# Softmax sums taken from the empty half of the values' stationary tile, in a fused vision-and-text block on one core

## What was changed

The values' stationary tile is filled with ones where it held zeros. The even head's tile then gives values in its first sixteen rows and sums in the other sixteen; the odd head's tile gives the reverse. The two are no longer accumulated but go to two banks, "B.even" and "B.odd". `b_sums` and its bank are gone. ScalarE takes the logarithm of both banks (through a scale and a bias of zero or one for each partition, so that rows of values become log 1 = 0) and copies the even values under a mask. VectorE adds the two logarithms, and adds the odd values to the even ones. A product with a permutation matrix (`b_swap`) brings the sums' logarithms to the sixteen partitions that hold the values; ScalarE takes exp of their negative, and VectorE multiplies. The order of steps on all engines, the banks' uses and the written-out drain are new.

```diff
-FIRST, LAST = -1, NG + 4
+FIRST, LAST = -2, NG + 4
...
-            def b_sums(g, k):
-                ps = use(g, "B.den") if k == 0 else banks[BANK_OF[g, "B.den"]]
-                for h in range(2):
-                    read(pe, g, f"B.shifted{k}.{h}")
-                for o in range(2):
-                    for r in range(4):
-                        src = pt[:, k, r, :].rearrange("p (c o t) -> p c o t", c=2, o=2)[:, :, o, :]
-                        mm = pe.matmul(ps[32 * r:32 * r + 32, 2 * k * S:(2 * k + 2) * S],
-                                       const("den", S)[:, 32 * o:32 * o + 32], src, start=(o == 0), stop=(o == 1),
-                                       skip_group_check=True)
-                if k == 1:
-                    done(mm, g, "B.den")
...
             def b_mix(g, k):
...
+                ps = (banks[BANK_OF[g, "B.even"]], banks[BANK_OF[g, "B.odd"]])
                 for c in (2 * k, 2 * k + 1):
                     t = slice(c * S, (c + 1) * S)
                     for o in range(2):
                         j = 2 * (c % 2) + o
                         for r in range(4):
                             v = vp2[:, c, r, :, :].rearrange("p a b -> p (a b)")[:, 32 * o:32 * o + 32]
-                            mm = pe.matmul(ps[32 * r:32 * r + 32, t], v, pt[:, k, r, j * S:(j + 1) * S],
-                                           start=(o == 0), stop=(o == 1), skip_group_check=True)
+                            mm = pe.matmul(ps[o][32 * r:32 * r + 32, t], v, pt[:, k, r, j * S:(j + 1) * S],
+                                           start=True, stop=True, skip_group_check=True)
+                        if c == 3 and o == 0:
+                            done(mm, g, "B.even")
                 if k == 1:
-                    done(mm, g, "B.o")
+                    done(mm, g, "B.odd")
+
+            def b_swap(g):
+                pe.wait_ge(s_both, g + 1)
+                product(g, "B.swap", swap_half[:], den_log[:, 0, :])
...
-            def sums_log(g):
-                ps = full(act, g, "B.den")
-                drain(act.activation(rden[:], ps[:, 0:N], ACT.Ln), g, "B.den")
+            def b_den_log(g, o):
+
+                ps = full(act, g, "B.odd" if o else "B.even")
+                if g:
+                    full(act, g - 1, "B.swap")
+                act.activation(den_log[:, o, :], ps[:, 0:N], ACT.Ln, bias=const("odd" if o else "even"),
+                               scale=const("even" if o else "odd")).then_inc(s_dlog[o], 1)
+
+            def b_numer_even(g):
+                ps = full(act, g, "B.even")
+                if g:
+                    read(act, g - 1, "B.odd")
+                drain(act.mul(numer[:, 0, :], ps[:, 0:N], const("even")), g, "B.even")
...
-            dve.memset(vp2[:], 0.0)
+            dve.memset(vp2[:], 1.0)
...
+            def b_log_sum(g):
+                for o in range(2):
+                    dve.wait_ge(s_dlog[o], g + 1)
+                dve.tensor_tensor(den_log[:, 0, :], den_log[:, 0, :], den_log[:, 1, :], ALU.add).then_inc(s_both, 1)
+
+            def b_numer(g):
+
+                ps = full(dve, g, "B.odd")
+                read(dve, g, "B.even")
+                dve.wait_ge(s_dlog[1], g + 1)
+                if g:
+                    dve.wait_ge(s_o2, g)
+                drain(dve.scalar_tensor_tensor(out=numer[:, 1, :], in0=ps[:, 0:N], scalar=const("odd"),
+                                               in1=numer[:, 0, :], op0=ALU.mult, op1=ALU.add), g, "B.odd")
+
             def b_divide(g):
-                dve.wait_ge(s_rden, g + 1)
-                ps = full(dve, g, "B.o")
-                drain(dve.tensor_tensor(o2[:], ps[:, 0:N], rden[:], ALU.mult), g, "B.o")
+                read(dve, g, "B.swap")
+                read(dve, g, "B.odd")
+                if g:
+                    full(dve, g - 1, "B.wo")
+                dve.tensor_tensor(o2[:], numer[:, 1, :], rden[:], ALU.mult).then_inc(s_o2, 1)
```

The head of TensorE's new turn (the rest of the orders is left out):

```diff
             for i in range(FIRST, STEADY):
-                at(a_scores, i - 1, 2)
-                at(b_sums, i - 3, 0)
-                at(b_sums, i - 3, 1)
...
                 at(b_mix, i - 3, 0)
                 at(b_mix, i - 3, 1)
...
                 at(a_q_imag, i)
                 at(a_q_real, i)
...
+                at(b_k, i - 2)
+                at(c_rank, i - 4)
+                at(b_swap, i - 3)
+                at(b_q, i - 2)
+                at(ahead, i + 1, 7, 8)
+                at(a_scores, i, 0, first=True)
+                at(a_mix, i - 1, 3)
+                at(ahead, i + 1, 8, 10)
+                at(b_wo, i - 3)
```

More of the change, by code:

```diff
@@ new lines @@
+    ("A.gate", "s3", NG - 1), ("B.even", "s1", NG - 3), ("B.odd", "s2", NG - 3), ("C.rank", "x", NG - 4),
+    ("B.q", "s0", NG - 2), ("B.swap", "x", NG - 3), ("B.k", "s3", NG - 2), ("A.yvar", "y", NG - 1),
+    ("B.wo", "s1", NG - 3), ("B.v", "x", NG - 2), ("B.scores1.0", "s0 s1", NG - 2), ("B.scores1.1", "s2 s3", NG - 2),
+    ("C.rows1", "y", NG - 3), ("B.max_t1", "y", NG - 2), ("B.scores0.0", "s0 s1", NG - 2),
+    ("B.scores0.1", "s2 s3", NG - 2), ("A.out", "z", NG - 1), ("C.rows0", "x", NG - 3), ("B.hrows", "y", NG - 2),
@@ new lines @@
+    ("B.shifted1.0", "s0 s1", NG - 2), ("B.shifted1.1", "s2 s3", NG - 2), ("B.max_t0", "x", NG - 2),
+    ("B.center", "z", NG - 1), ("B.shifted0.0", "s0 s1", NG - 2), ("B.shifted0.1", "s2 s3", NG - 2),
+    ("B.var", "x", NG - 1), ("B.even", "s3", NG - 2), ("B.odd", "s0", NG - 2), ("B.k", "s1", NG - 1),
+    ("B.v", "z", NG - 1), ("B.swap", "x", NG - 2), ("B.q", "s2", NG - 1), ("B.wo", "s3", NG - 2),
+    ("C.rank", "x", NG - 3), ("B.scores1.0", "s0 s1", NG - 1), ("B.scores1.1", "s2 s3", NG - 1),
@@ new lines @@
+    ("C.rows1", "x", NG - 2), ("C.rows0", "x", NG - 2), ("B.max_t1", "z", NG - 1), ("B.scores0.0", "s0 s1", NG - 1),
+    ("B.scores0.1", "s2 s3", NG - 1), ("B.shifted1.0", "s0 s1", NG - 1), ("B.shifted1.1", "s2 s3", NG - 1),
+    ("B.max_t0", "y", NG - 1), ("B.shifted0.0", "s0 s1", NG - 1), ("B.shifted0.1", "s2 s3", NG - 1),
+    ("B.even", "y", NG - 1), ("B.odd", "s0", NG - 1), ("C.rank", "z", NG - 2), ("B.swap", "x", NG - 1),
+    ("B.wo", "s2", NG - 1), ("C.rows1", "s0", NG - 1), ("C.rows0", "s1", NG - 1), ("B.hrows", "z", NG - 1),
@@ L107 @@
+    ("C.rank", "z", NG - 1),
 ]
@@ new lines, in _ @@
+                at(b_swap, i - 3)
[5 more added lines that the diff above has]
+                at(b_wo, i - 3)
+                at(b_scores, i - 2, 1, first=True)
+                at(c_rows, i - 3, 0)
+                at(ahead, i + 1, 10, 12)
+                at(c_rows, i - 3, 1)
+                at(b_max_t, i - 2, 1)
+                at(b_scores, i - 2, 0)
@@ L728, in _ @@
+                at(ahead, i + 1, 12, 13)
+                at(a_gate, i - 1)
+                at(b_values, i - 2)
+                at(a_scores, i, 1)
+                at(ahead, i + 1, 13, 14)
+                at(a_yvar, i - 1)
+                at(ahead, i + 1, 14, 18)
+                at(b_shifted, i - 2, 1)
                 at(b_hrows, i - 2)
-                at(c_rows, i - 3, 1)
-                at(b_shifted, i - 2, 1)
+                at(b_max_t, i - 2, 0)
                 at(a_out, i - 1)
-                at(b_max_t, i - 2, 0)
@@ new lines, in _ @@
+                at(b_shifted, i - 2, 0)
+                at(a_mix, i, 0)
+                at(a_mix, i, 1)
+                at(b_center, i - 1)
+                at(a_scores, i, 2)
+                at(ahead, i + 2, 0, 2)
+                at(a_center, i + 1)
+                at(ahead, i + 2, 2, 5)
+                at(a_scores, i, 3)
+                at(a_mix, i, 2)
+                at(ahead, i + 2, 5, 6)
+                at(a_var, i + 1)
+                at(ahead, i + 2, 6, 7)
+                at(b_var, i - 1)
@@ L762, in _ @@
+            a_gate(NG - 1)
+            a_mix(NG - 1, 3)
+            b_mix(NG - 3, 0)
+            b_mix(NG - 3, 1)
+            c_rank(NG - 4)
+            b_q(NG - 2)
+            b_swap(NG - 3)
+            b_k(NG - 2)
             a_yvar(NG - 1)
@@ L764, in _ @@
             b_values(NG - 2)
-            b_max_t(NG - 2, 0)
[L766 to L771, removed]
+            b_scores(NG - 2, 1, first=True)
+            c_rows(NG - 3, 1)
+            b_max_t(NG - 2, 1)
+            b_scores(NG - 2, 0)
+            a_out(NG - 1)
+            c_rows(NG - 3, 0)
+            b_hrows(NG - 2)
+            first_list()
+            b_shifted(NG - 2, 1)
+            b_max_t(NG - 2, 0)
             b_center(NG - 1)
-            b_shifted(NG - 2, 1)
+            b_shifted(NG - 2, 0)
             b_var(NG - 1)
[L775 to L780, removed]
-            first_list()
             b_mix(NG - 2, 0)
             b_mix(NG - 2, 1)
+            b_k(NG - 1)
+            b_values(NG - 1)
+            b_swap(NG - 2)
+            b_q(NG - 1)
+            b_wo(NG - 2)
+            c_rank(NG - 3)
             b_scores(NG - 1, 1, first=True)
-            b_wo(NG - 2)
+            c_rows(NG - 2, 1)
+            c_rows(NG - 2, 0)
```

(217 more changed lines are left out.)

208 lines of the change are left out of this document (61 added, 147 removed), and 19 rows, old and new, of the table USES.

## What the kernel has to compute

```python
h = tok_ref(x, W, b, class_token, pos_embed)          # patches @ W + b, class token, times pos
h = concatenate([h, txt], axis=1)
h = h + attn_ref(layernorm(h), ...)                   # A: complex linear attention with a decay mask, gated
h = h + ffn_ref(layernorm(h), ...)                    # B and C, below

def ffn_ref(x, ...):
    q, k, v = x @ Wq + bq, x @ Wk + bk, x @ Wv + bv   # 8 heads of 16
    scores = einsum('bqhd,bkhd->bhqk', q, k) / sqrt(16)
    attn = softmax(scores, axis=-1)
    o = einsum('bhqk,bkhd->bqhd', attn, v).reshape(b, s, d) @ Wo + bo
    t = layernorm(x + o).reshape(b * s, d)
    probs = softmax(t @ gate_W + gate_b, axis=-1)     # 8 experts, the best one is taken
    hid = gelu(t @ W1[e] + b1[e]);  out = (hid @ W2[e] + b2[e]) * max(probs)
    return out
```

## Baseline

| | before |
|---|---|
| median of 3 runs | 1286.87 us |
| the profiled execution's own time | 1288.14 us |
| its span in the profile | 1285.9 us |
| TensorE matmul busy | 1248.1 us (97%), 15904 instructions |
| TensorE weight load busy (beside the matmuls) | 926.1 us (72%) |
| VectorE busy | 996.7 us (78%) |
| ScalarE busy | 796.8 us (62%) |
| GpSimd busy | 412.3 us (32%) |
| granted TensorE clock, share of full speed | 0.99 |

### Profiler output for the unedited kernel

The page is one execution under the profiler, slowest core; times in us unless marked ns, Lnnn a source line. Parts: engine busy times, 40 slices in busy tenths (PEclk is TensorE's granted clock), DMA queues, the critical chain, the costliest instruction groups (busy, mean ns, idle before and its releaser), DMA issues.

```text
span 1285.9 us, 43225 instructions
## 1 busy us (share of the span) xinstructions
PE 1248.1 (97%) x15904; PEld 926.1 (72%) x15905; DVE 996.7 (78%) x2436; ACT 796.8 (62%) x1795; POOL 412.3 (32%) x268
## 2 busy tenths in 40 slices
PE   7999999999999999999999999999999886999998
PEld 5567677666666776677777777767666555999998
DVE  2777888888888888888888888888888866777776
ACT  3366666666666666666666666666666664555555
POOL 0000322232232232232232222222222146656666
PEclk9999999999999999999999999999999988999999
DMA  9432333333333333333333333333330013543332
GB/s 390 160 103 79 92 93 92 92 92 93 92 92 92 92 92 93 92 92 92 92 92 93 92 92 93 92 93 93 92 93 16 15 19 82 138 111 101 104 98 66
DMA packets 95146, 124.80 MB, mean 97 GB/s; under 512 B 56619, under 2 KB 77149, under 8 KB 94592
## 3 DMA queue, kind: packets, MB, share of 16 engines
q1 hardware_dynamic: 38400, 102.47, 25.4%
q0 software_dynamic: 56576, 19.93, 7.5%
HBM read 101.27 MB, written 20.82 MB: 95 GB/s over the span
## 4 chain that ended last, share of the span: by engine, by line
PE 80%; DVE 8%; issue 5%; DVEq 4%; ACT 1%; DMA 1%; POOL 1%; SPq 0%; POOLq 0%; ACTq 0%
PE bank_emb L476 21%; PE bank_s L533 9%; PE bank_x L547 7%; PE bank_y L456 7%; PE bank_s L620 4%; PE bank_s L597 4%; PE bank_z L456 4%; PE bank_y L632 3%; PE bank_y L650 3%; DVEq L1776 3%; DVE home_x L1780 3%; PE bank_z L580 2%; PE bank_s L456 2%; PE bank_y L673 1%; PE bank_s L826 1%
## 5 line engine op out<-in xcount | busy, mean ns | idle before, releaser
L1843 POOL DMA_INDIRECT expert_rows<-row_sb,placei x128 | 282.6, 2208 | 570.4 <-issue 400.0
L476 PE MATMUL bank_emb<-home_x 128*128 128x256 f32 (+1 forms) x1216 | 343.3, 397 | 5.9 <-DMA home_x<-in_x_main 5.9
L476 PEld LDWEIGHTS bank_emb<-home_x 128*128 128x128 f32 (+1 forms) x1216 | 212.7, 192 | 89.2 <-issue 63.1
L1308 DVE TENSOR_TENSOR home_s<-bank_s,con 97x776 f32<-97x776 f32 x256 | 239.5, 957 | 20.2 <-PE bank_s L533 20.1
L1860 POOL DMA_INDIRECT out_tokens<-yo,tok x104 | 120.1, 1155 | 73.7 <-issue 48.2
L1325 DVE TENSOR_REDUCE mx<-bank_s 97x8 f32<-97x776 f32 x128 | 117.9, 963 | 31.3 <-PE bank_s L597 31.1
L1060 ACT ACTIVATE home_s<-bank_s 97x776 f32<-97x776 f32 x128 | 97.6, 815 | 60.1 <-PE bank_s L620 59.9
L533 PE MATMUL bank_s<-qm,xn 32*97 32x452 f32 x1024 | 130.5, 577 | 1.6 <-DVE vp L1315 1.2
L547 PEld LDWEIGHTS bank_x<-home_s,vp 97*32 97x32 f32 x4096 | 89.7, 110 | 33.0 <-issue 29.3
L547 PE MATMUL bank_x<-home_s,vp 97*32 97x97 f32 x4096 | 111.8, 248 | 1.5 <-DVE vp L1315 1.2
L826 PE MATMUL bank_s<-w2e,home_s 128*128 x832 | 109.7, 275 | 0.0
(11 more groups left out here) (291 smaller groups left out, 2356.4 us busy)
## 6 DMA issues: line engine op xcount, KB each, us to landing
home_x<-in_x_main SPq DMA_DIRECT2D x96, 768.0 KB, 4.5
home_x<-expert_rows SPq DMA_DIRECT2D x104, 129.0 KB
w1e<-in_exp_w SPq DMA_DIRECT2D x1, 2576.0 KB, 11.6
txt<-in_txt_t SPq DMA_DIRECT2D x32, 64.0 KB, 3.4
w2e<-in_exp_w SPq DMA_DIRECT2D x1, 2048.0 KB, 16.0
expert_rows<-row_sb,placei POOLq DMA_INDIRECT x128, 8.7
out_tokens<-yo,tok POOLq DMA_INDIRECT x104
home_x<-in_x_tail SPq DMA_DIRECT2D x32, 48.0 KB, 3.2
```

The costliest lines, as they stand in the source:

```text
L476: mm = pe.matmul(banks["emb"][:, 0:NPG], wtok[0:k, c, :], x_sb[0:k, c, :], start=(c == 0), stop=(c == KC - 1))
L1308: ins = dve.tensor_tensor(sm[:, k % 2, 2 * h:2 * h + 2, :], pair(h), decay, ALU.mult)
L1843: pool.indirect_dma_start(out=rows[:, :], out_offset=bass.IndirectOffsetOnAxis(ap=placei[:, k, c:c + 1], axis=0), in_=row_sb[:, k, c, E:E ...
```

## On the chip

New time over old: 1.0225, so slower.

The changed kernel takes 1316.43 us, the median of eight runs (1309.87 to 1319.29), against 1286.66 us for the kernel before in its eight; the ratio is 1.0225, with a 95% interval of 1.0205 to 1.0245. The forecast was 1265 us, so the kernel is slower where a gain was expected, by 51 us more than forecast.

The account below looks back on a forecast made before the run. TensorE was taken to bound the kernel where the change acts. From 1286.9 us, 22.4 came off (0.70 net for each of 32 groups) and 1 was added, giving about 1265 us, range 1256 to 1280.

Parts of the forecast that it names:

- the longer chain from mixing to output product: Steady groups: sum and swap lengthen this path; most waits expected covered, 0 to 5 us allowed for the rest.
- The sums' pass: Steady groups: removing the 32 matmul instructions of the softmax sums was to free 1.35 us of TensorE a group.
- The fear that VectorE would become the bound: Steady groups: added sums take VectorE to about 26.8 of 30.5 us, 88%; arriving last would cost 1 us or more each.
- a net 0.70 us saved in every group: TensorE, steady groups: 1.35 us of sums removed less 0.65 for the swap; 22.4 us over 32 groups.
- The term that was counted as zero: End of the stage, reordered: could give or take some microseconds, counted as zero.
- The side that was named as the risk: Every group: VectorE arrives last, 32 us of waits against 22.4 saved, about 1296 us; slower by over 0.2% had chance 0.08.

## Afterwards

### Why the prediction was wrong

**What held.** TensorE bounds the steady groups, before and after: it is busy for 499 and then 497 of 500 us, and the longer chain from mixing to output product causes no recurring wait there. The sums' pass, a product of the exponentials with ones, did take 1.35 us a group. The fear that VectorE would become the bound did not come true in the steady turns, although it has more to do there (423 us of 500, from 410). The forecast took the 500 us for 16 groups and so had 25.6 us of VectorE's work in each; with a turn of 31.86 us it is 26.1. It put VectorE at 88% busy, and 85% was measured.

**The step that failed: a net 0.70 us saved in every group.** That was 1.35 us for the sums' pass less 0.65 for the swap, the added product that brings the sums to the values' partitions. It took the duration of a product from two that stood side by side and let every other step keep its own, while the change reorders all of them. A steady turn went from 31.86 to 32.03 us with 30 fewer matmul instructions in it. Added up from one group of instructions to the next, over 16 to 22 turns, the sums' 1.35 us are gone, the eight products of 388 columns take 0.97 us more than the seven before (the forecast had 0.65 for one more; the swap alone took 0.74), the split products of the norms take 0.12 less, and steps whose work is the same take longer:

| step, same instructions | before, us a turn | after |
|---|---|---|
| softmax mixing | 1.35 | 1.48 |
| embedding | 8.63 | 8.76 |
| routing rows | 1.10 | 1.20 |
| attention values | 0.87 | 0.97 |
| rows of the residual | 0.44 | 0.52 |
| transposed maxima | 0.18 | 0.29 |

None of this is a wait that the profile names. Two things are seen behind it.

The first is the neighbours: where a step stands next to one of another tile shape (full 128-wide, 97x32 or 32x97), one of the two mostly takes about 0.1 us longer. The softmax mixing took 1.35 and 1.37 us in the two kernels where another 97x32 step follows it, and 1.46 to 1.49 in the four where another shape does, with one bank or two and in either order. Moving one embedding chunk of the kernel before between two small-tile steps, with no work added, made the turn 32.40 us and the kernel 1303.93 us, 1.3% slower; 0.31 us of each turn are such changes, and the rest is a bank that is asked for too soon. The Trainium skill, "TensorEngine Tiling (Array Packing)", section "Tiling Modes", says that "Changing tiling mode (not just tile) drains the TensorE". By that rule a full product between small-tile ones costs twice, and the trace agrees: with the chunk moved, the mixing in front of it took 0.81 us instead of 0.70, and the four embedding instructions, parted, 1.17 instead of 0.97.

The second is a wait that the list leaves out. The first transposed maxima start 0.12 us after VectorE's maximum ends in every turn of the new order, with either arithmetic, against 0.80 us in the old; this would account for the 0.10 us of the routing rows, which stand in front of them.

With the old arithmetic put back in the new order, the four rows from the routing down were as in the changed kernel (1.21, 0.97, 0.52, 0.29 us), and with the new arithmetic in the old order they were as before (1.10, 0.87, 0.44, 0.18): they belong to the order. The two things do not add up to it. The traces have 16 changes a turn between full and small tiles in the kernel before, and 18 in the new order. Two more cost 0.31 us where the chunk was moved, about a third of the 0.89 us that the new order costs (below); with the 0.1 of the hidden wait about half of it stays open.

**The term that was counted as zero: the drain.** The drain is the written-out end of the first stage; the forecast let its new order give or take some microseconds. From the last embedding chunk to the first expert tile the kernel went from 87.5 to 107.6 us, two thirds of the whole loss. At steady pace the matmuls behind that mark would take 57.5 and 59.8 us (instruction counts times their mean start-to-start time in steady turns), so 18 of the 20 us are lost time. The new arithmetic in the old order of the drain took 94.1 and 95.9 us there, the old arithmetic in the new order 111.9: the new order adds 12 to 24 us, the new arithmetic 7 to 8 in the old order. In the changed kernel the granted clock is at half, 1.2 GHz, for 41 us at a stretch. In the 11.3 us before it fell TensorE was busy for 8.1, with waits of 0.2 to 1.2 us before products; in the kernel before the longest stretch at half in the drain is 6.8 us. With products that nobody reads put into the gaps the clock stayed up (0.92 for the same 33 us, against 0.50), the way to the first expert tile took 101.2 us in the profile, and the timed kernel 1313.68 us: a gain that lies inside the spread of the runs. Nor does a low clock alone make the loss: with the new arithmetic in the old order, small tiles kept together, it was at half for the last 23.5 us of a drain of 95.9. The rest is waits in the reordered chain of the last groups; which of them costs what was not tried.

**The main cause.** The new order of steps took the gain and brought the loss. In the written-out drain, which went from 87.5 to 107.6 us, two thirds of the whole loss, it is worth 12 to 24 us. In the steady turns it took back the saving of the arithmetic, so that 28 turns came to 899.4 us instead of 892.0, where 872 were forecast. With the old arithmetic in the new order the kernel took 1376.83 us, at 33.99 us a turn, of which 1.24 are a wait for the values' bank; the 32.75 that are left say that the order costs 0.89 us a turn and the arithmetic saves 0.72.

That the arithmetic by itself pays is worked out and not measured: both kernels that had it in nearly the old order were slower than the one before. With the steps placed by hand the first took 1337.76 us and the second, with small tiles kept together, 1324.16. Their turns of 33.43 and 32.87 us hold two waits each, and without these they are 32.05 and 31.72, or 31.48 with the waits priced from start to start. So in the old order the arithmetic saves at best 0.14 to 0.38 us a turn, and beside it the new order costs only 0.3 to 0.6. The first has 18 changes between full and small tiles a turn and the second 16, and the 0.33 us between them is near the 0.31 of the moved chunk. Whether the 0.72 can be had without the new order stays open.

**The side that was named as the risk.** The other side was given as 1296 us, by VectorE's arriving last in every group, 1 us or more each time. The kernel did come out slower, but by another way and by 20 us more; the one place where VectorE is late in every steady turn costs about 0.1 us.

### What to carry to other kernels

When TensorE is the bound and its steps are reordered, price a step by the time to the next step's start with the neighbours that it will have, and count how often the tile shape changes in a turn. Here two more changes between full and small tiles (18 for 16) went with 0.31 and 0.33 us, and the list of waits shows none of it. Where a step starts at the same short distance behind another engine's end in every turn (0.12 us here), look for a wait that the list leaves out. Judge a written-out drain by its own marks, from the last steady step to the next stage, since it has slack of another kind and may lose the clock. When order and arithmetic change together, run each alone before the sum is believed; but expect waits where an order was laid out for the banks of the other arithmetic, and price them in one way throughout.

### What the runs showed of the hardware

One more change from small tiles to full products and back cost 0.31 us in the run with one chunk moved (0.70 to 0.81 us for the mixing before it, 0.97 to 1.17 for the embedding's four instructions). A change between the two small shapes, 97x32 to 32x97, cost 0.09 us (0.70 to 0.79). A logarithm on ScalarE with a scale and a bias from a column for each partition took 670 ns for 128x388, against 495 without. A matmul group's busy time can hide a wait: the product of `woc` is listed with 0.81 us of busy time both in the kernel before and in the one with the chunk moved, while the variance's second product started 0.83 us after it in one (710.33 to 711.16) and 1.02 in the other (689.35 to 690.37).
